# Cross-attention and FFN in one kernel: the FFN of the step in front moves ahead of the queries on TensorE

## The diff under test

Behind the scores TensorE does the FFN of the step in front first and the queries second. VectorE takes the FFN's result (`finish`) between its next two transposes and adds the bias to the queries behind them. ScalarE's `q_spread_two` moves behind the copies of the probabilities in all steps.

```diff
 ScalarE
                 exps(p)
-                if not (is_first(p) or is_last(p)):
-                    q_spread_two(p + 1)
                 for g in range(GROUPS):
                     probs_copy(p, g)
-                if is_first(p):
+                if not is_last(p):
                     q_spread_two(p + 1)
                 if p in (1, 2):
                     x_copy(2 * p + 1, bank_c)
 VectorE
                 nxt = (p + 1, 1 - par, half + par)
+                if not (first or last):
+                    turns(*nxt, (0,))
+                if not first:
+                    finish(p - 1, 1 - par)
+                if not (first or last):
+                    turns(*nxt, (1,))
                 if p < 2:
                     q_add(q_count(p), bank_c, p + 1, 1, 0, C)
 ...
-                if not (first or last):
-                    turns(*nxt, (0, 1))
-                if not first:
-                    finish(p - 1, 1 - par)
                 row_sums(p)
 TensorE
                 score(p)
                 if first:
                     transpose_x(1, bank_a)
+                if not first:
+                    feed_forward(p - 1)
                 if p < 2:
                     queries(bank_c, p + 1, 1, 0, C)
 ...
-                if not first:
-                    feed_forward(p - 1)
                 if p in (1, 2):
                     pe.wait_ge(q_copied, q_count(p))
                     transpose_x(2 * p + 1, bank_c)
```

## The computation

```python
Q = layernorm(x) @ Wq.T + bq
K = ctx @ Wk.T + bk
attn = softmax(Q @ K.T / sqrt(512))
x = x + attn @ ctx
out = x + (layernorm(x) @ sign) * softplus(scale)
```

## The kernel as it stood

| | before |
|---|---|
| median of 3 runs | 495.1 us (494.76 to 496.19) |
| the profiled execution: its own time, its span | 495.8 us, 494.2 us |
| TensorE matmuls busy (PE) | 484.1 us, 98% |
| VectorE busy (DVE) | 387.6 us, 78% |
| ScalarE busy (ACT) | 303.4 us, 61% |
| share of the chain that ended last | PE 81%, DMA 8%, DVE 6%, ACT 2% |

### One profiled run, no edit

The page is one execution under the profiler, slowest core; times in us unless marked ns, Lnnn a source line. Parts: engine busy times, 40 slices in busy tenths (PEclk is TensorE's granted clock), DMA queues, the critical chain, the costliest instruction groups (busy, mean ns, idle before and its releaser), DMA issues.

```text
span 494.2 us, 13365 instructions
## 1 busy us (share of the span) xinstructions
PE 484.1 (98%) x5690; PEld 275.4 (56%) x5690; DVE 387.6 (78%) x624; ACT 303.4 (61%) x796; POOL 32.1 (7%) x92
## 2 busy tenths in 40 slices
PE   7999999999999999999999999999999999999997
PEld 4565464574736556473645647474655647364545
DVE  2798989879888969888896978888797777778623
ACT  3295668556684966667595766668486626456420
POOL 1100010101001010000101000000100000000000
PEclk9999999999999999999999999999999999999999
DMA  8996855918567391937649193855819284680000
GB/s 280 419 378 277 326 234 188 383 45 336 213 246 324 131 417 61 377 155 295 273 154 409 53 411 131 319 230 202 367 53 423 94 341 190 255 294 20 21 19 19
DMA packets 22336, 115.65 MB, mean 234 GB/s; under 512 B 3481, under 2 KB 3705, under 8 KB 9993
## 3 DMA queue, kind: packets, MB, share of 16 engines
q1 hardware_dynamic: 21776, 114.75, 59.8%
q10 hardware_dynamic: 502, 0.06, 0.1%
HBM read 111.13 MB, written 3.67 MB: 232 GB/s over the span
## 4 chain that ended last, share of the span: by engine, by line
PE 81%; DMA 8%; DVE 6%; ACT 2%; SPq 1%; issue 1%; DVEq 0%
PE attended L847 31%; PE scores L872 28%; PE bank_c L811 8%; DMA keys<-in_ctx 5%; DVE turned L505 3%; PE scores L832 2%; PE bank_a L882 2%; PE bank_a L881 2%; PE bank_a L885 2%; PE scores L902 2%; DMA x_norm<-in_x 2%; DMA keys<-in_L_xattn_Wq 2%; ACT probs L419 1%; DVE gmax L586 1%; PE bank_b L832 1%
## 5 line engine op out<-in xcount | busy, mean ns | idle before, releaser
L505 DVE STREAM_TRANSPOSE turned<-keys 128x768 f32<-128x768 f32 x244 | 219.4, 947 | 3.3 <-DMA keys<-in_ctx 2.3
L872 PE MATMUL scores<-turned,qT 32*56 32x384 f32 (+1 forms) x3072 | 171.0, 478 | 0.8 <-DVE turned L505 0.7
L847 PE MATMUL attended<-keys,probsT 125*56 125x512 f32 x768 | 168.2, 594 | 0.9 <-ACT probsT L378 0.9
L872 PE MATMUL scores<-turned,queries_of 32*56 32x384 f32 (+1 forms) x1024 | 162.2, 478 | 0.0
L378 ACT ACTIVATE probs<-probs 32x128 f32<-32x128 f32 (+1 forms) x240 | 72.1, 300 | 75.5 <-DVE probs L626 70.0
L872 PEld LDWEIGHTS scores<-turned,qT 32*56 32x56 f32 x3072 | 90.2, 124 | 50.3 <-issue 20.6
L847 PEld LDWEIGHTS attended<-keys,probsT 125*56 125x56 f32 x768 | 52.5, 130 | 104.4 <-issue 102.8
L378 ACT ACTIVATE qT<-queries_of 32x448 f32<-32x448 f32 (+2 forms) x182 | 95.6, 525 | 8.5 <-DVE queries_of L578 2.3
L872 PEld LDWEIGHTS scores<-turned,queries_of 32*56 32x56 f32 x1024 | 63.0, 124 | 26.3 <-issue 18.2
L419 ACT ACTIVATE probs<-scores,ebias 120x512 f32<-120x512 f32 x48 | 32.5, 685 | 52.1 <-DVE ebias L593 52.1
L378 ACT ACTIVATE xnT<-xn_turned 32x128 f32<-32x128 f32 (+1 forms) x192 | 56.4, 294 | 8.1 <-DVE xn_turned L548 3.6
(11 more groups left out here) (120 smaller groups left out, 339.7 us busy)
## 6 DMA issues: line engine op xcount, KB each, us to landing
keys<-in_ctx SPq DMA_DIRECT2D x95, 1024.0 KB, 8.6
x_norm<-in_x SPq DMA_DIRECT2D x32, 112.0 KB
x_res<-in_x SPq DMA_DIRECT2D x32, 112.0 KB
out<-x1n SPq DMA_DIRECT2D x30, 112.0 KB
keys<-in_ctx SPq DMA_DIRECT2D x1, 896.0 KB
keys<-in_L_xattn_Wk SPq DMA_DIRECT2D x1, 768.0 KB, 6.6
keys<-in_L_xattn_Wq SPq DMA_DIRECT2D x1, 768.0 KB, 8.5
probsT<-in_L_ffn_sign SPq DMA_DIRECT2D x2, 256.0 KB, 20.4
```

Of the source, the lines that this page charges most:

```text
L505: nc.vector.transpose(turned[:, j % SLOTS, :, :, :, :].rearrange("p g b k c -> p (g b k) c"), keys[par][:, :, :, :, QUAD * j:QUAD * (j + 1 ...
L847: mm = pe.matmul(attended[b * HALF:b * HALF + T, :], probsT[0:Q, k, b * HALF:b * HALF + T], keys[par][0:Q, g, b, k - KPG * g, :], start=(k ...
L872: mm = pe.matmul(columns[b * HALF:b * HALF + T, :, :, 0:n], q, turned[rows, j % SLOTS, :, b, :, 0:n], start=(j == 0), stop=(j == J - 1))
```

## On the chip

New time over old: 1.0027, so close to no change.

| | before | after |
|---|---|---|
| median of 16 runs | 495.99 us | 497.03 us |
| ratio, 95% interval | | 1.0027 [1.0015, 1.0039] |
| the profiled execution: its own time, its span | 495.8 us, 494.2 us | 497.2 us, 495.4 us |
| PE, DVE, ACT busy | 484.1, 387.6, 303.4 us | 484.3, 387.2, 303.6 us |
| share of the chain that ended last | PE 81%, DMA 8%, DVE 6%, ACT 2% | PE 90%, DMA 2%, DVE 5%, ACT 2% |

A forecast was written before the change was run, and what follows sets the result against it. The prediction took TensorE, busy 98% of the span, to bound the kernel. It added 1.0 us for step 1 and 0.7 us for step 2 to 495.1 us, giving 496.8 us, with a range of 495.2 to 498.2 us.

The forecast's parts named there:

- a loss over 0.3%: Whole kernel: slower by over 0.3%, given chance 0.54, against 0.36 for within 0.3% and 0.10 for faster by over 0.3%.
- An ordinary step stays as it was: Ordinary steps: TensorE hardly waits between scores and weighted sum, as queries and FFN together outlast the softmax; no gain from reordering.
- The transposes of x wait for the addition, and both delays reach the end: Steps 1 and 2: TensorE waits until VectorE has read the queries from bank_c; delays of 1.0 and 0.7 us reach the end.
- For step 2 the forecast was 0.7 us: Step 2: TensorE stands still for VectorE's addition, 0.62 us, and the hand-overs, about 0.7 us in all.
- The delay of step 1 makes the load of x later, and the chain follows that load: Behind step 1: keys are released later, hence the load of x, which the chain then follows for 10.18 us.
- The rival that the load absorbs the delay: Transfers behind step 1 absorb its delay, leaving 0.7 us and 495.8 us; no chance of its own was given.
- The term of step 1, 1.0 us: Step 1: two transposes and the FFN's result delay VectorE's addition; transposes of x begin near 75.8 instead of 74.73.
- buys nothing: Before the copies of probabilities: removing ScalarE's 1.18 us of query copies gains nothing, since it waits 0.65 us for transposes.
- costs nothing: Behind the copies of probabilities: query copies add no time, since ScalarE waits 3.84 us before the next step's first copies.

## Afterwards

### Why the prediction was right, and where its sum was not

The main cause: with the FFN in front, TensorE stands still in steps 1 and 2, 1.4 us for VectorE's addition to the queries before it transposes x into the same bank, and 0.8 us in step 1 for the FFN's input; in steps 13 and 14 waits of 0.9 us go, as ScalarE's copies of probabilities no longer stand behind copies of queries. By stages of the two traces, steps 1 and 2 lost 2.45 us, steps 13 and 14 gained 1.13 us, and the ten steps between changed by 0.17 us. The kernel measured slower by 0.27% (ratio 1.0027, interval 1.0015 to 1.0039), 1.3 us. With the queries put back in front of the FFN in steps 1 and 2 alone it took 494.65 us, 0.9979 of the kernel before: the loss lies in these two steps.

- **496.8 us were predicted, 497.03 us measured.** Beside a kernel before that by then stood at 495.99 us instead of 495.1, the move was 1.3 us where 1.7 us were forecast; that the totals lie only 0.2 us apart is in part luck with the base. The greater chance had been given to a loss over 0.3%; at 0.27% it stayed just under that.
- **An ordinary step stays as it was: right.** From the end of step 2 to that of step 12 the two traces differ by 0.17 us in 284.
- **The transposes of x wait for the addition, and both delays reach the end: right in the mechanism.** TensorE waited 0.72 us in each of the two steps. With x transposed into another bank that wait was gone, steps 1 and 2 took 1.61 us less, and the ratio fell to 1.0003 [0.9988, 1.0017]. For step 2 the forecast was 0.7 us, and the lag behind the kernel before grew by 0.70 us there (from 1.47 to 2.17).
- **The delay of step 1 makes the load of x later, and the chain follows that load: right in the first, not in the second.** The load came 1.24 us later, but the chain of the kernel after stays on TensorE there, which carries the delay itself. The rival that the load absorbs the delay measured 0.22 us (the lag went from 1.47 to 1.25 us).
- **The term of step 1, 1.0 us: mis-sized, and for the wrong reason; it measured 1.75 us** (from 0.28 us ahead of the kernel before at the end of step 0 to 1.47 behind it at the end of step 1). It held VectorE to be late, by its two transposes and the FFN's result in front of the addition, and took the FFN to start straight behind the scores. But the FFN first waited 0.78 us for its input, the queries ended later, and VectorE waited 0.84 us for them. TensorE stood for 0.78 us and, for the addition, 0.72 us; the remaining 0.25 us is about what it needs to start again (last section). The wait for the input could have been read before: ScalarE's high part ended at 69.06, 0.7 us after TensorE had gone from the scores to the queries at 68.34.
- **Taking ScalarE's first copies of queries from in front of the copies of probabilities "buys nothing": wrong in steps 13 and 14.** It was read from a step with a full load of queries. In steps 13 and 14 TensorE has 1.8 us of queries and not about 3.2, and the path to the weighted sum ran through the 1.17 us of copies. With only these copies moved, and TensorE in its old order, the two steps took 0.90 us less (54.53 us instead of 55.43); that kernel's whole time, 495.33 us, ratio 0.9987 [0.9972, 1.0002], agrees but would not show it alone.
- **What went wrong in the sum** is therefore a term that was 0.75 us too small (step 1, 1.75 us for 1.0) and one put at nothing that gave back 1.13 us (steps 13 and 14), while the third was right (step 2, 0.70 us for 0.7). The two errors largely cancel, and so far the nearness of the total is luck.
- **Putting those copies behind the copies of probabilities "costs nothing": right,** and leaving them in front would have cost much: with them put back in front, and the new order on TensorE, the kernel took 514.59 us in one run, since TensorE waited 16.0 us for the copies of probabilities.

By the Trainium skill, in "PSUM — Partial Sum Buffer", section "Engine vs sequencer instructions", matmuls start and complete in program order. The trace agrees: while the FFN of step 1 waited 0.78 us for its input, the queries behind it, which had run at that point in the old order, did not start.

### What to carry to other kernels

On an engine that is busy nearly all the time, what stands second matters by what it covers: the later of two pieces hides the hand-over of the earlier one's result, and the first must have its input when the piece before it ends. Before a swap, list for each kind of step who waits for either piece, and look at the odd steps (the first ones with extra work, the last ones with less) in the trace one by one; the middle ones, which one looks at first, showed nothing here. And when a result comes later, every in-order queue that waits for it has to be reordered with it: here, by one run, that was the difference between 1.3 and 18.6 us.

### What the runs showed of the hardware

By these traces a wait costs TensorE a little more than its idle time. The four transposes of x hold the chain for 0.63 us behind the wait, but for 0.41 us where they follow other matmuls (the run with the old order in steps 1 and 2), a difference of 0.22 us each time. For the FFN it was less: its first matmul holds the chain for 0.49 us behind the wait of step 1, and for 0.42 us straight behind the scores of step 2. The granted clock was 1.0 in the profiled execution of every run here, so this is not the clock's doing.
